# A third PSUM bank for the first attention pass, wider mask products, and new slot tables

**Profiler page.** One profiled execution on the slowest core, in us unless ns is written; L12 is line 12 of the kernel. 1 busy time (PEld: TensorE's weight loads), 2 busy tenths in 40 slices (PEclk: granted clock), 3 DMA queues, 4 the chain that ended last, 5 costly groups with the idle time before them and its releaser, 6 DMA issues.

```text
span 1493.2 us, 30375 instructions
## 1 busy us (share of the span) xinstructions
PE 1258.0 (84%) x12316; PEld 632.6 (42%) x12316; DVE 990.1 (66%) x2112; ACT 880.3 (59%) x1115; POOL 379.4 (25%) x569
## 2 busy tenths in 40 slices
PE   3688788889988998888898999988989899888864
PEld 2333344444544445443544444434544444434323
DVE  5687566566676677757666687756666677766733
ACT  2046465665656676665656667665665766666652
POOL 4143611221213220321203120311213130022561
PEclk9589899998989999999999999999999999999998
DMA  8211522303323231403323041411324122211210
GB/s 245 78 46 59 155 73 70 105 28 103 112 70 102 62 108 44 128 17 106 104 74 106 20 136 34 121 63 60 105 77 132 35 76 95 64 39 40 57 53 14
DMA packets 108875, 120.19 MB, mean 80 GB/s; under 512 B 12096, under 2 KB 95168, under 8 KB 108736
## 3 DMA queue, kind: packets, MB, share of 16 engines
q1 hardware_dynamic: 100288, 90.38, 19.6%
q0 software_dynamic: 8448, 27.88, 6.6%
HBM read 78.63 MB, written 40.89 MB: 80 GB/s over the span
## 4 chain that ended last, share of the span: by engine, by line
PE 59%; DVE 21%; POOL 6%; issue 6%; ACT 6%; DMA 1%; SPq 1%; POOLq 0%; DVEq 0%; ACTq 0%
PE PS L1009 16%; DVE mx L1223 14%; PE PS L974 12%; PE PS L991 6%; PE PS L931 5%; PE PS L914 3%; PE PS L918 3%; PE PS L955 3%; PE PS L934 3%; PE PS L979 2%; PE PS L997 2%; ACT PR L801 2%; POOL w1G L624 1%; DVE st L1114 1%; POOL w2G L633 1%
## 5 line engine op out<-in xcount | busy, mean ns | idle before, releaser
L1223 DVE TENSOR_REDUCE mx<-PS 128x1 f32<-128x512 f32 (+3 forms) x1280 | 765.6, 632 | 346.0 <-PE PS L979 231.5
L801 ACT ACTIVATE PR<-PS 128x1024 f32<-128x1024 f32 (+3 forms) x768 | 606.0, 809 | 444.9 <-PE PS L997 276.8
L974 PE MATMUL PS<-Kop,Qop 64*128 64x512 bf16 (+3 forms) x1536 | 435.0, 346 | 118.3 <-DVE mx L1223 113.3
L991 PE MATMUL PS<-Qop,Kop 64*128 64x512 bf16 (+3 forms) x1536 | 349.2, 337 | 14.8 <-ACT PR L801 12.9
L1009 PE MATMUL PS<-PR,vbuf 128*32 128x512 f32 (+3 forms) x3072 | 341.6, 518 | 0.6 <-ACT PR L801 0.4
L974 PEld LDWEIGHTS PS<-Kop,Qop 64*128 64x128 bf16 x1536 | 130.9, 95 | 427.2 <-DVE mx L1223 329.0
L979 PE MATMUL PS<-idb,mk 64*128 64x64 bf16 x2048 | 191.0, 195 | 0.0
L979 PEld LDWEIGHTS PS<-idb,mk 64*128 64x128 bf16 x2048 | 162.6, 98 | 50.5 <-issue 8.7
L997 PE MATMUL PS<-idb,mk 64*128 64x64 bf16 x2048 | 173.7, 194 | 0.0
L991 PEld LDWEIGHTS PS<-Qop,Kop 64*128 64x128 bf16 x1536 | 106.5, 95 | 114.4 <-ACT PR L801 59.5
L997 PEld LDWEIGHTS PS<-idb,mk 64*128 64x128 bf16 x2048 | 138.8, 97 | 29.0 <-issue 2.9
(11 more groups left out here) (103 smaller groups left out, 1111.0 us busy)
## 6 DMA issues: line engine op xcount, KB each, us to landing
Qop<-qst SPq DMA_DIRECT2D x64, 256.0 KB, 2.7
Kop<-kst SPq DMA_DIRECT2D x64, 256.0 KB, 3.1
kst<-parts SPq DMA_DIRECT2D x32, 256.0 KB, 2.6
qst<-parts SPq DMA_DIRECT2D x16, 384.0 KB, 2.5
kst<-parts SPq DMA_DIRECT2D x32, 128.0 KB, 2.4
qst<-parts SPq DMA_DIRECT2D x16, 256.0 KB, 2.7
Qop<-mrow SPq DMA_DIRECT2D x256, 3.0 KB
onum<-osb SPq DMA_DIRECT2D x256, 16.0 KB
```

The lines of the kernel that those rows point to most:

```text
L801: act.activation(PR[:, c % 4, :, 0:n], PS[:, 2 * (c % 2):2 * (c % 2) + 2, 0:n], ACT.Exp)\
L974: last = pe.matmul(PS[:, 5 + k % 2, n * e:n * e + n], Qop[r, par, a, P * i:P * i + P], Kop[r, kb, a, 512 * c:512 * c + n], start=True, sto ...
L991: last = pe.matmul(PS[:, 2 * (c % 2) + j, 0:n], Kop[r, kb, a, P * kt:P * kt + P], Qop[r, par, a, q0:q0 + n], start=True, stop=not DIAG[t])
L1223: dve.tensor_reduce(mx[:, par, i, 2 * heads[0] + j:2 * heads[-1] + j + 1:2, c], PS[:, 5 + k % 2, 0:n * len(heads)].rearrange("p (h n) -> p ...
```

**Timings so far.**

| | before |
|---|---|
| time of three runs | 1510.15, 1509.77, 1496.3 us; median 1509.77 |
| the profiled execution's own time | 1494.97 us |
| its span, first to last instruction | 1493.2 us |
| mean granted TensorE clock | 0.937 |
| busy TensorE, weight loads, VectorE, ScalarE, POOL | 84%, 42%, 66%, 59%, 25% |

**Task.**

```python
x = L0_attn_x
xn = _layernorm(x)
# branch 1: four transformer layers, 16 heads of 8 features
for i in range(4):
    h = layer_norm(y, ln1_w[i], ln1_b[i])
    q, k, v = split(h @ Wi[i].T + bi[i])
    scores = q @ k.T / sqrt(8) + causal + alibi_slope[head] * (key - query)
    y = y + (softmax(scores) @ v) @ Wo[i].T + bo[i]
    h = layer_norm(y, ln2_w[i], ln2_b[i])
    y = y + gelu(h @ W1[i].T + b1[i]) @ W2[i].T + b2[i]
attn = layer_norm(y, final_w, final_b)
# branch 2: mixture of 8 experts, the two best for each token
top_w, sel = top_k(xn @ router_w + router_b, 2)
gates = softmax(top_w)
ffn = sum over experts e of gate_e * (gelu(xn @ w1[e] + b1[e]) @ w2[e] + b2[e])
return x + attn + ffn
```

**Modification.**

**A third bank.** `BARE` names six of the 32 units, in which few contents stand: the first and third of the first phase, and the third of each even and of the last phase. There a step may go to bank 7, where the order leaves four halves clear on either side of any use by contents. `banks_at` picks for each step the free bank that was used longest ago, and the step waits for the reduction of the step that used it last. The last two steps of a unit go to banks 5 and 6 in any case. Before a step in bank 7 TensorE waits until all contents issued so far are taken out, and before the next contents until the last such step is reduced. `maximum` reads the bank that `banks_at` names.

```diff
-                if k >= 2 or not first:
-                    pe.wait_ge(S["s_p1m"], P1N * U + k - 1)
+                if same > -3 and (k >= 2 or not first):
+                    pe.wait_ge(S["s_p1m"], P1N * U + same + 1)
...
                 for e, a in enumerate(heads):
-                    last = pe.matmul(PS[:, 5 + k % 2, n * e:n * e + n], Qop[r, par, a, P * i:P * i + P],
-                                     Kop[r, kb, a, 512 * c:512 * c + n], start=True, stop=not diagonal)
-                    if diagonal:
-                        for side in range(2):
-                            at = n * e + n - P + ROWS * side
-                            last = pe.matmul(PS[:, 5 + k % 2, at:at + ROWS], mk1[r, side, :], idb[r, r],
-                                             start=False, stop=side == 1)
+                    last = pe.matmul(PS[:, bank, n * e:n * e + n], Qop[r, par, a, P * i:P * i + P],
+                                     Kop[r, kb, a, 512 * c:512 * c + n], start=e == 0, stop=not diagonal)
+                if diagonal:
+                    heads_of_bank = PS[:, bank, 0:n * len(heads)].rearrange("p (h n) -> p h n", n=n)
+                    for side in range(2):
+                        at = n - P + ROWS * side
+                        last = pe.matmul(heads_of_bank[:, :, at:at + ROWS], mk1[r, side, :],
+                                         idb[r, r].unsqueeze(1).to_broadcast([ROWS, len(heads), ROWS]),
+                                         start=False, stop=side == 1)
...
+                def first_pass_step(U, par, j, nth, k, emitted):
+                    where = banks_at(b, f, q, j)[k]
+                    if where[0] == 7:
+                        taken(emitted)
+                    p1_step(U + 1, 1 - par, (j + 1) % 4, nth + par, k, where=where)
+                    if where[0] == 7:
+                        seventh[0] = P1N * (U + 1) + k + 1
...
+                                if seventh[0]:
+                                    pe.wait_ge(S["s_p1m"], seventh[0])
+                                    seventh[0] = 0
```

**Tables.** Fourteen of the sixteen pace strings change, each by steps moved one or a few halves, with 40 steps in each unit as before; many contents move by one to five slots. The entries of which more is said below:

```diff
 "odd"
-        recip=(90, 8), norm=(95, 13), hi=(31, 42), mid=(32, 54), final=(64, 71)),
+        recip=(90, 8), norm=(95, 12), hi=(30, 44), mid=(34, 55), final=(62, 71)),
 "even"
-              "002111110101202111101102011010011101220100111031",
+              "002111110101102301011020111010011011220100111031",
...
-            ((73,), 'turn3', 1, 146),
+            ((70,), 'turn3', 1, 140),
...
-        recip=(88, 2), norm=(94, 9), hi=(35, 47), mid=(35, 49), final=(73, 81)),
+        recip=(88, 2), norm=(94, 8), hi=(35, 47), mid=(35, 49), final=(72, 80)),
 "last"
-        gelu=(13, 25, 62, 83), stats2=(1, 14), stats1=(19, 39),
+        gelu=(13, 25, 62, 86), stats2=(1, 14), stats1=(19, 36),
```

More of the change, by code:

```diff
@@ L107 @@
+        recip=(90, 8), norm=(95, 12), hi=(30, 44), mid=(34, 55), final=(62, 71)),
     "even": dict(
[L108 to L111 removed]
+        pace=("200111111101001120102011110110220200111111012110",
+              "000002321201011200011111110202010110111010221101",
+              "002111110101102301011020111010011011220100111031",
+              "011012011011210011101010011314011101011010111102"),
@@ L112 @@
         contents=(
[3 rows of a table removed]
[3 rows of a table added]
             ((22,), 'h', (1, 1), 45), ((23,), 'h', (1, 2), 46), ((23,), 'h', (1, 3), 47), ((24,), 'turn1', 1, 50),
[6 rows of a table removed]
-        gelu=(14, 29, 56, 84), stats2=(1, 14), stats1=(19, 36),
-        recip=(88, 2), norm=(94, 9), hi=(35, 47), mid=(35, 49), final=(73, 81)),
[6 rows of a table added]
+        gelu=(13, 29, 56, 84), stats2=(1, 14), stats1=(19, 36),
+        recip=(88, 2), norm=(94, 8), hi=(35, 47), mid=(35, 49), final=(72, 80)),
     "last": dict(
-        pace=("011110111200111112011110011111011110001210120112",
-              "000003311111001101121101110102101101111111011111",
-              "011111021110001110102121011011011201012020111111",
+        pace=("011110111001121112011110011111011110001210120112",
+              "000102212111001101121101110102101101111120011111",
+              "011111021110000111110212101011011201010201211111",
@@ L876, in _ @@
             pe.sem_inc(S["s_pv"], CR_PV)
+            seventh = [0]
             def taken(n):
@@ L961, in project, with p1_step @@
                 last.then_inc(S["s_full"], 1)
-            def p1_step(U, par, kb, nth, k, first=False):
+            def p1_step(U, par, kb, nth, k, first=False, where=None):
                 i, j, c, n, heads = P1_STEPS[k]
+                bank, same = (5 + k % 2, k - 2) if where is None else where
                 if k == 0:
@@ L1022, in phase @@
                         for k in steps_at(b, f, q, j, 2 * s):
-                            p1_step(U + 1, 1 - par, (j + 1) % 4, nth + par, k)
+                            first_pass_step(U, par, j, nth, k, base + sum(e[0][0] < SLOTS * j + s for e in contents))
                         p2_pair(U, par, j, nth, s)
@@ L1047, in phase @@
                         for k in steps_at(b, f, q, j, 2 * s + 1):
-                            p1_step(U + 1, 1 - par, (j + 1) % 4, nth + par, k)
+                            first_pass_step(U, par, j, nth, k, base + sum(e[0][0] <= SLOTS * j + s for e in contents))
                         if s == 0 and not (f is None and j == 0):
@@ L1218, in final, with maximum @@
                     dve.wait_ge(S["s_fin"], 3 * (2 * row + c) + k + 1)
-            def maximum(U, par, k):
+            def maximum(U, par, k, bank=None):
                 i, j, c, n, heads = P1_STEPS[k]
+                bank = 5 + k % 2 if bank is None else bank
                 dve.wait_ge(S["s_p1"], P1N * U + k + 1)
                 dve.tensor_reduce(mx[:, par, i, 2 * heads[0] + j:2 * heads[-1] + j + 1:2, c],
-                                  PS[:, 5 + k % 2, 0:n * len(heads)].rearrange("p (h n) -> p h n", n=n), AXX, ALU.max)\
+                                  PS[:, bank, 0:n * len(heads)].rearrange("p (h n) -> p h n", n=n), AXX, ALU.max)\
                     .then_inc(S["s_p1m"], 1)
@@ L1254, in phase @@
                     for step in steps_at(b, f, q, j, k):
-                        maximum(U + 1, 1 - par, step)
+                        maximum(U + 1, 1 - par, step, banks_at(b, f, q, j)[step][0])
                     for n, (_, kind, which, away) in enumerate(at["contents"]):
```

23 lines of the change are left out of this document (10 added, 13 removed), and 50 rows, old and new, of the table contents.

**Forecast.** The prediction saw TensorE (59% of the span) and VectorE (21%) sharing the path, TensorE waiting for reductions to free PSUM banks. It summed 13.6 + 1.6 + 1.6 + 2 = 18.8 us off 1509.8, forecasting 1491 us, range 1468 to 1506.

**Outcome.** The edit saved 0.86% of the run time.

The changed kernel takes 1490.53 us in the median of ten executions (1485.73 to 1493.88), the kernel before 1504.26 in ten beside them: a ratio of 0.9914, 95% interval 0.9887 to 0.994. The forecast of 1491.0 us is met to half a microsecond. The sum behind it isn't, as the profile shows at once. The first lines are the page's: the clock, the chain's shares by engine, the row maxima, the loads of the first pass's mask products.

The account below looks back on a forecast made before the run.

Parts of the forecast that it names:

- Third bank: In six units, TensorE runs one product further ahead, at most 0.61 us per VectorE idle stretch: 13.6 us together.
- Last phase: Third unit: statistics moved from slot 39 to 36 let POOL come sooner, removing TensorE's wait for `mp`: 1.6 us.
- Merged masks: Eight two-head steps per unit issue two mask products instead of four, 0.006 us saved each, 256 times: 1.6 us.
- Tables elsewhere: In the other 26 units, shifted steps meet or miss one 0.61 us reduction: 6 us either way, gain of 2.
- Nothing here raises the clock for sure: TensorE's granted clock: no sure rise from the change, so the forecast was the base less 18.8 us.
- The clause that a move of the clock by more than 0.02: Sign of being wrong: a granted clock moving by more than 0.02, which alone is worth 17 us.
- The base: Time before the change, from which 18.8 us was subtracted: 1509.77 us, median of three runs.
- VectorE's rate: Rival: trains of reductions end when they ended before, so the third bank gives nothing; 1504.6 us, chance 0.16.
- Waits for `orec`: Rival: re-made tables put waits elsewhere, normalisation a slot sooner, VectorE held for `orec`; up to 12.5 us, 1503.5, chance 0.12.
- Larger gain: Rival: tables win 6 us and TensorE fills all 21.5 us of empty time; 1479, down to 1464, chance 0.12.
- Dear merged product: Rival: a product writing two separate runs holds the array 0.19 us, costing 40 us on the path; 1532.8, chance 0.08.
- exposed loads: Rival: the 512 removed weight loads, 98 ns each, were not hidden, 30 us more gain; 1461, chance 0.02.

**Why the prediction was right, and its sum was not.**

- **Third bank, 13.6 us.** The mechanism is right, the size 9.3 (10.3 at equal clock). The mis-sized term is the even third unit's: 1.49 us each, not 2.49. Ahead of VectorE's longest idle stretches TensorE wasn't waiting for a bank but was at other work. First and last phase together came out as counted (6.4 against 6.1), but by luck: the largest part, 4.3 for the first phase's third unit, measured 1.0 to 2.6. What the count couldn't see is that the even unit's bank is free in time only if `turn2` goes earlier, at a price in the unit before.
- **Last phase, 1.6 us.** Wrong as a mechanism. The wait of the earlier trace rows went, and two others came: 1.1 us for the bank's last reduction and 2.1 us for POOL one unit earlier, where before has 1.0 us for `hb`. In the two runs with the new last table and no bank there, the third unit still waits 1.0 us for `mp`. The prediction named VectorE as next in line and priced it at nothing more. What the last table is worth as a whole wasn't run by itself.
- **Merged masks, 1.6 us.** Right as far as it can be told, 0.8 to 2.4 measured. The removed loads were hidden, so what the Trainium skill ("TensorE: Matmul & The Clock Gate", Part 3, "The mechanism") says of loads under products of the same row group isn't borne out: 512 more cost at most 2.4 us, 5 ns each. Nor is what the Trainium skill ("PSUM — Partial Sum Buffer", "Specifications (TRN2)") says of non-contiguous access patterns, for two runs of 64 neighbours: 0.055 us per product.
- **Tables elsewhere, 2 us (at most 6).** This is the step that failed. All four together bring 9.5 us (old tables 1499.99, new 1490.53; 9 by the ratios), the last phase's entry above among them. Two of them are each larger than my bound: the odd table brings 20.6 us by itself, on the kernel before, and the even one costs 14.4 in the changed kernel. I had priced a shifted step by the reduction that it meets, 0.61 us, and not by what the clock does.
- **The clock.** "Nothing here raises the clock for sure" was the wrong reading: the median went from 0.927 to 0.937, 32 us less at half clock, 32 x 0.335 = 11 of the 14 us won; the rest fell by only 2.1 us, 1429.8 to 1427.7. The price that the earlier trace rows gave, 17 us for 0.02, was sound: the fit gives 0.02 x 2 x 1504 x 0.335 = 20. The clause that a move of the clock by more than 0.02 would make the number wrong named the danger; it moved by 0.010, and the sum's other errors happened to offset it.
- **The base.** I subtracted 18.8 from 1509.77, the median of three; over 68 executions it is 1503.9, from which the same sum would have given 1485. The measured gain is 14 us, not 18.8. So the total is right by luck, by cancelling: too much for the bank and the last phase, too little for the odd table and its clock, nothing for the even table's loss, and a base 6 us too high.
- **Rivals.** VectorE's rate: out, the bank is worth 9 us. Waits for `orec`: 12.7 us against 13.5, out; but the first units of the even phases did get longer, which was its sign, and tables that put waits elsewhere did come true in the even phases, with other waits. Dear merged product and exposed loads: out. Larger gain: not in this kernel; the low end of its range is about where the old even table with zero products lands.

Open: which entries of the odd table bring its 6.4 us of rest; which of the even table lengthen the first units; what the first and the last table are worth alone; why TensorE's clock falls after some waits and not after others of the same length (the two of 0.9 us in the second even units leave it at 1.00); and whether more than part of the three shortened units' 6 us arrived with the zero products in the odd fourth units.

**What to carry to other kernels.**

When a schedule is re-made, compare it by unit, with the granted clock beside each duration, before you credit the new mechanism: here each of the two largest effects was a table. A resource that gains a second user gains its waits too; follow who must leave it, and when, one unit back. Where TensorE's clock falls after its waits, a wait costs more than its length, and empty work in a gap that is waiting time anyway can win what a better order didn't (8.8 us here). A forecast that hits the time can still have the wrong parts; check each term against its own unit.

**What the hardware showed that I had not expected.**

- In the profile of before, units 2 to 31 hold 20 falls of the clock from 1.00 to 0.50 (2.4 to 1.2 GHz). Ahead of 19 of them, ended at most 4.2 us earlier, stands a wait of TensorE of 0.5 to 1.75 us, most often for `mx`. The reverse doesn't hold: of 117 waits of that length that began at full clock, 87 had no fall during them or in the 4.2 us behind them.
- Products with a weight of zeros held the clock: with six of 512 columns in the gaps of the odd fourth unit it went from 0.92 to 1.00, in all three.
- A microsecond at half clock goes with 0.335 us more time in this kernel, not half of one. That part of TensorE's slower work lies beside other engines' would explain it; no run tried that.
